# A graph network on one core: another order of the work ahead of its first layer

## The edit

TensorE's order becomes: both halves of the node projection, the edge counts in a bank of their own, the edge sums in three parts (high 0, high 1, low 0, low 1, high 2, low 2) in another bank, the front of the first layer (transposes of `nodes` and the product with `mixT`), then the edge projection. SyncE loads `x` and the `Wn` units ahead of the edge features and waits for nothing of the bias rows. These go through ScalarE's DMA queue, with two writes in place of six, and VectorE splits them ahead of the one-hots. There are fewer filling products. Most of the removed lines that only moved are left out here.

```diff
@@ -41,7 +41,8 @@
 PRELUDE = 4
-EDGE_CUTS = [0, EC // 2, EC]
+EDGE_CUTS = [0, 6, 12, EC]
+EDGE_PARTS = len(EDGE_CUTS) - 1
 def place(u):
...
-W_START, W_WEIGHTS, W_HOTS, W_NORM, W_PROB, W_BLOCK, W_COPY, W_B1 = 8, 12, 8, 10, 4, 12, 2, 6
+W_START, W_WEIGHTS, W_NORM, W_PROB, W_BLOCK, W_COPY, W_B1 = 6, 3, 10, 4, 12, 2, 6
...
@@ -248,33 +249,14 @@
...
+            sp.dma_start(x[:, :], x_in).then_inc(sem("x_in"), 16)
+            load(0, place(0), 0)
             sp.dma_start(edge_idx[:, EC:2 * EC], dst_in).then_inc(sem("dst_in"), 16)
             sp.dma_start(edge_idx[:, 0:EC], src_in).then_inc(sem("src_in"), 16)
-            sp.dma_start(x[:, :], x_in).then_inc(sem("x_in"), 16)
...
             load(1, place(1), 1)
-            sp.wait_ge(sem("row_parts"), 1)
...
             load(2, place(2), 2)
-            sp.wait_ge(sem("row_scratch"), 96)
...
+            for i in range(EDGE_PARTS):
+                load_edges(i)
             for j in range(REGION):
                 if j < PRELUDE:
...
                 load(PRELUDE + j, j * UNIT, j)
+                if j == 0:
+                    load(3, place(3), 3)
+                    sp.dma_start(cols[:, :], cols_in).then_inc(sem("cols_in"), 16)
+                    sp.dma_start(blka[:, :], blka_in).then_inc(sem("blka_in"), 16)
+                    sp.dma_start(blk[:, :], blk_in).then_inc(sem("blk_in"), 16)
             load_vectors("c1")
...
+            def edge_counts():
+                for k in range(EC):
+                    mm = pe.matmul(G[0][:, 0:P], dst_hot[:, k, :], src_edge[:, k, 0:P], start=(k == 0), stop=True,
+                                   skip_group_check=True)
+                mm.then_inc(sem("cnt_psum"), 1)
             def edge_sums(i, low=False):
                 for k in range(EDGE_CUTS[i], EDGE_CUTS[i + 1]):
-                    o, moving = (P, features_low) if low else (0, src_edge)
-                    mm = pe.matmul(G[0][:, o:P + DE], dst_hot[:, k, :], moving[:, k, :],
+                    mm = pe.matmul(A[2][:, 0:DE], dst_hot[:, k, :],
+                                   features_low[:, k, :] if low else src_edge[:, k, P:P + DE],
                                    start=(k == 0 and not low), stop=True, skip_group_check=True)
                 return mm
+            def edge_highs(i):
+                pe.wait_ge(sem("features_high"), i + 1)
+                edge_sums(i)
+            def edge_lows(i):
+                pe.wait_ge(sem("features_low"), i + 1)
+                return edge_sums(i, low=True)
...
             keep_warm(A[3], W_WEIGHTS)
-            products(U_WN, A[0], actT, KC, 0, HALF, range(4), halves_of_actT(1))
...
             pe.wait_ge(sem("constants"), 2)
-            pe.wait_ge(sem("rows_ready"), 32)
-            add_row(A[0], "bn", 0, HALF).then_inc(sem("node_proj"), 1)
+            for half in range(2):
+                products(U_WN, A[half], actT, KC, half, HALF, range(KC), None if half else halves_of_actT(1))
+            for half in range(2):
+                pe.wait_ge(sem("rows_ready"), 32)
+                add_row(A[half], "bn", half * HALF, HALF).then_inc(sem("node_proj"), 1)
+            pe.wait_ge(sem("one_hots"), 2)
+            edge_counts()
+            edge_highs(0)
+            edge_highs(1)
+            edge_lows(0)
             pe.wait_ge(sem("cnt"), 1)
-            pe.transpose(T[0][:, 0:P], cnt[:, :], ident[:, :]).then_inc(sem("graph_T"), 1)
+            pe.transpose(G[1][:, 0:P], cnt[:, :], ident[:, :]).then_inc(sem("graph_T"), 1)
+            edge_lows(1)
+            edge_highs(2)
+            pe.wait_ge(sem("cntT"), 1)
+            pe.matmul(A[3][:, 0:P], onesf[:, :], cntT[:, :], start=True, stop=True)
+            pe.wait_ge(sem("blka_in"), 16)
+            pe.matmul(A[3][:, P:P + 2 * H1], blka[:, 0:P], blka[:, P:P + 2 * H1], start=True, stop=True
+                      ).then_inc(sem("wlr_psum"), 1)
+            edge_lows(2).then_inc(sem("edge_sums"), 1)
+            def fronts(l):
+                for half in range(2):
+                    pe.wait_ge(sem("nodes"), 2 * l + (half + 1))
+                    for c in range(HC):
+                        cc = half * HC + c
+                        mm = pe.transpose(T[half][:, c * P:(c + 1) * P], nodes[:, cc * P:(cc + 1) * P], ident[:, :])
+                    mm.then_inc(sem("actT_psum"), 1)
+                    for c in range(HC):
+                        cc = half * HC + c
+                        mm = pe.matmul(G[half][:, c * P:(c + 1) * P], nodes[:, cc * P:(cc + 1) * P], mixT[:, :],
+                                       start=True, stop=True)
+                    mm.then_inc(sem("agg_psum"), 1)
+            pe.wait_ge(sem("mixT"), 1)
+            fronts(0)
             pe.wait_ge(sem("edge_sum"), 1)
-            pe.transpose(T[1][:, 0:P], edge_sum[:, 0:P], ident[:, :])
-            pe.transpose(T[1][:, P:2 * P], edge_sum[:, P:2 * P], ident[:, :]).then_inc(sem("graph_T"), 1)
...
+            pe.transpose(A[1][:, 0:P], edge_sum[:, 0:P], ident[:, :])
+            pe.transpose(A[1][:, P:2 * P], edge_sum[:, P:2 * P], ident[:, :]).then_inc(sem("graph_T"), 1)
             pe.wait_ge(sem("edge_sumT"), 1)
+            pe.wait_ge(sem("degB"), 1)
+            pe.wait_ge(sem("wlr"), 1)
             arrived(U_WE, U_WE)
             for c in range(KC):
                 for k in range(2):
...
-            with pe.Fori(0, LAYERS) as l:
+            layer(0)
+            with pe.Fori(1, LAYERS) as l:
+                fronts(l)
                 layer(l)
@@ -878,23 +879,33 @@
                 u = slice(j * UNIT, (j + 1) * UNIT)
                 act.copy(highs_r[:, u], ring[:, u]).then_inc(sem("weight_high"), 1)
+            act.dma_start(rows_f, rows_in).then_inc(sem("rows_in"), 16)
             copy_actT(0)
-            for i in range(2):
+            act.wait_ge(sem("row_parts"), 1)
+            at = col = 0
+            for g in range(2):
+                act.dma_start(scratch[:, at:at + ROW_LEN[g]].rearrange("j (p c) -> p j c", c=ROW_COLS[g]),
+                              parts[:, :, col:col + ROW_COLS[g]]).then_inc(sem("row_scratch"), 16)
+                at += ROW_LEN[g]
+                col += ROW_COLS[g]
+            act.wait_ge(sem("row_scratch"), 32)
+            for g in range(2):
+                act.dma_start(row3[ROW_BASE[g]:ROW_BASE[g] + 3, 0:ROW_LEN[g]],
+                              scratch[:, g * ROW_LEN[0]:g * ROW_LEN[0] + ROW_LEN[g]]).then_inc(sem("rows_ready"), 16)
+            for i in range(EDGE_PARTS):
                 k = slice(EDGE_CUTS[i], EDGE_CUTS[i + 1])
                 act.wait_ge(sem(f"edges{i}_in"), 16)
                 act.copy(src_edge[:, k, P:P + DE], features[:, k, :]).then_inc(sem("features_high"), 1)
-            act.wait_ge(sem("cnt"), 1)
-            act.copy(edge_sum[:, :], G[0][:, P:P + DE]).then_inc(sem("edge_sum"), 1)
+            high_part(0, 0)
+            act.wait_ge(sem("wlr_psum"), 1)
+            act.copy(degB[:, :], A[3][:, 0:P]).then_inc(sem("degB"), 1)
+            act.copy(wlr[:, :], A[3][:, P:P + 2 * H1]).then_inc(sem("wlr"), 1)
+            act.wait_ge(sem("edge_sums"), 1)
+            act.copy(edge_sum[:, :], A[2][:, 0:DE]).then_inc(sem("edge_sum"), 1)
             act.wait_ge(sem("graph_T"), 2)
-            act.copy(edge_sumT[:, :, :].rearrange("p k n -> p (k n)"), T[1][:, 0:2 * P]
+            act.copy(edge_sumT[:, :, :].rearrange("p k n -> p (k n)"), A[1][:, 0:2 * P]
                      ).then_inc(sem("edge_sumT"), 1)
-            high_part(0, 0)
...
             high_part(0, 2)
...
             step(v.tensor_copy(colf[:, :], iota_i[:, P:2 * P]))
+            v.wait_ge(sem("rows_in"), 16)
+            step(v.tensor_copy(parts[:, 0, :], rows_f[:, :]))
+            step(v.tensor_tensor(rows_r[:, :], rows_f[:, :], parts[:, 0, :], ALU.subtract))
+            step(v.tensor_copy(parts[:, 1, :], rows_r[:, :]))
+            step(v.tensor_tensor(rows_f[:, :], rows_r[:, :], parts[:, 1, :], ALU.subtract))
+            v.tensor_copy(parts[:, 2, :], rows_f[:, :]).then_inc(sem("row_parts"), 1)
...
+            v.wait_ge(sem("ident"), 1)
+            v.tensor_copy(identb[:, :], ident[:, :]).then_inc(sem("identb"), 1)
+            def low_part(l, j):
+                v.wait_ge(sem("weight_high"), REGION * l + (j + 1))
+                u = slice(j * UNIT, (j + 1) * UNIT)
+                v.tensor_tensor(lows_r[:, u], ring[:, u], highs_r[:, u].bitcast(F32), ALU.subtract
+                                ).then_inc(sem("weight_low"), 1)
+            def feature_low(i):
                 k = slice(EDGE_CUTS[i], EDGE_CUTS[i + 1])
                 v.wait_ge(sem("features_high"), i + 1)
                 v.tensor_tensor(features_low[:, k, :], features[:, k, :], src_edge[:, k, P:P + DE].bitcast(F32),
                                 ALU.subtract).then_inc(sem("features_low"), 1)
...
+            def copy_nodes(half):
+                v.wait_ge(sem("node_proj"), half + 1)
```

(53 more changed lines are left out.)

## What the kernel has to compute

```python
nodes = x @ Wn.T + bn                       # 128 x 768
edge_proj = edge_features @ We.T + be       # edge_features: 2176 x 256
for l in range(3):
    msgs = nodes[src] + nodes[dst] + edge_proj
    agg = segment_sum(msgs, dst, 128)
    h = concatenate([nodes, agg]) @ W1[l].T + b1[l]
    h = relu(layernorm(h) * ln_g[l] + ln_b[l])
    nodes = h @ W2[l].T + b2[l] + nodes
# then self-attention over the nodes, and three graph attention networks
```

## The kernel as it stood

| | |
|---|---|
| time, median of 3 | 277.38 us (276.24 to 278.02) |
| the profiled execution | 276.67 us, its span 274.9 us |
| busy share of the span | TensorE 90%, VectorE 77%, ScalarE 44%, GpSimd 5% |
| chain that ended last, by engine | TensorE 37%, VectorE 32%, DMA 10%, issue 8%, ScalarE 6% |
| DMA | 58.48 MB, 213 GB/s over the span |
| mean granted TensorE clock | 0.986 of full speed |

### Its profile

How to read it: one execution, slowest core, us unless ns; L and a number is a source line. 1 busy time by engine, 2 the same in 40 slices (tenths; PEclk the granted TensorE clock), 3 DMA queues, 4 the chain that set the end, 5 groups by cost and what they waited for, 6 DMA issues and landing times.

```text
span 274.9 us, 3838 instructions
## 1 busy us (share of the span) xinstructions
PE 247.5 (90%) x1332; PEld 190.0 (69%) x1343; DVE 211.8 (77%) x448; ACT 122.0 (44%) x173; POOL 14.5 (5%) x32
## 2 busy tenths in 40 slices
PE   7896899899999999899994989999999999989980
PEld 3483789589958995785773858765574688859850
DVE  4744799698969896999998687887343527989965
ACT  3410777548753965316552203771232226637100
POOL 4012220000000000000000000000000000000000
PEclk9999999999999999999997999999999999999996
DMA  6969998976696579999639435008063009100001
GB/s 213 410 154 331 421 416 311 318 269 232 236 369 214 211 287 364 420 420 416 271 102 419 170 111 232 2 0 325 0 231 114 0 4 379 77 0 2 0 1 57
DMA packets 12491, 58.48 MB, mean 213 GB/s; under 512 B 2679, under 2 KB 3127, under 8 KB 12087
## 3 DMA queue, kind: packets, MB, share of 16 engines
q1 hardware_dynamic: 12476, 58.30, 56.4%
HBM read 57.82 MB, written 0.47 MB: 212 GB/s over the span
## 4 chain that ended last, share of the span: by engine, by line
PE 37%; DVE 32%; DMA 10%; issue 8%; ACT 6%; SPq 3%; POOL 1%; DVEq 1%; POOLq 0%; ACTq 0%
DMA ring<-in_stream 6%; PE bank L425 6%; DVE highs L1318 5%; DVE lows L1123 5%; DVE nodes L1285 4%; PE bank L567 4%; PE bank L560 4%; PE bank L562 3%; PE bank L462 3%; PE bank L463 3%; PE bank L465 3%; DMA region<-in_rows 2%; DMA row_parts<-parts 2%; POOL rstd L379 1%; DVE lows L1318 1%
## 5 line engine op out<-in xcount | busy, mean ns | idle before, releaser
L1123 DVE TENSOR_TENSOR lows<-ring,highs 128x1536 fp32r<-128x1536 f32 x30 | 51.6, 1752 | 1.5 <-ACT highs L879 1.1
L879 ACT CAST highs<-ring 128x1536 fp32r<-128x1536 f32 x30 | 42.6, 1484 | 9.6 <-DMA ring<-in_stream 9.6
L560 PE MATMUL bank<-highs,act_parts 128*128 128x384 f32 x108 | 38.1, 353 | 1.5 <-ACT act_parts L927 0.9
L562 PE MATMUL bank<-lows,act_parts 128*128 128x384 f32 x108 | 36.3, 336 | 0.0
L403 PE MATMUL bank<-warm 128*128 128x512 bf16 x127 | 32.9, 401 | 2.3 <-POOL warm L360 1.3
L425 PE MATMUL bank<-ring,actT 128*128 128x384 f32 x72 | 25.0, 493 | 0.9 <-DMA ring<-in_stream 0.9
L403 PEld LDWEIGHTS bank<-warm 128*128 128x128 bf16 x136 | 13.3, 102 | 15.9 <-issue 3.3
L560 PEld LDWEIGHTS bank<-highs,act_parts 128*128 128x128 f32 x108 | 20.3, 188 | 4.8 <-issue 2.6
L946 ACT CAST lows<-ring 128x1536 fp32r<-128x1536 f32 x14 | 20.2, 1483 | 7.3 <-PE bank L412 5.9
L567 PE MATMUL bank<-highs,act_parts 128*128 128x384 f32 x108 | 20.7, 336 | 0.0
L562 PEld LDWEIGHTS bank<-lows,act_parts 128*128 128x128 f32 x108 | 20.3, 188 | 0.0
(11 more groups left out here) (226 smaller groups left out, 438.9 us busy)
## 6 DMA issues: line engine op xcount, KB each, us to landing
ring<-in_stream SPq DMA_DIRECT2D x65, 768.0 KB, 7.0
ring<-in_edge SPq DMA_DIRECT2D x1, 1152.0 KB, 9.0
ring<-in_edge SPq DMA_DIRECT2D x1, 1024.0 KB, 5.6
region<-in_att SPq DMA_DIRECT2D x1, 1024.0 KB, 4.7
att_c<-in_att SPq DMA_DIRECT2D x1, 768.0 KB, 16.3
pair<-in_att SPq DMA_DIRECT2D x1, 768.0 KB, 8.4
region<-in_att SPq DMA_DIRECT2D x1, 768.0 KB, 6.4
x<-in_x SPq DMA_DIRECT2D x1, 384.0 KB, 3.6
```

What stands on the lines that cost most here:

```text
L560: pe.matmul(bank_[:, 0:HALF], high, highs_r[:, b:b + HALF], start=(k == 0), stop=False)
L562: pe.matmul(bank_[:, 0:HALF], high, lows_r[:, b:b + HALF], start=False, stop=False)
L879: act.copy(highs_r[:, u], ring[:, u]).then_inc(sem("weight_high"), 1)
L1123: v.tensor_tensor(lows_r[:, u], ring[:, u], highs_r[:, u].bitcast(F32), ALU.subtract).then_inc(sem("weight_low"), 1)
```

## On the chip

Change in run time: +5.9%.

| | before | after |
|---|---|---|
| median of 4 runs each | 277.69 us | 293.50 us |
| ratio of after to before | | 1.0588 (95% interval 1.0557 to 1.0619) |
| profiled span | 274.9 us | 292.4 us |
| mean granted TensorE clock | 0.986 | 0.942 |
| first half of the first layer's first projection, end of its row product | 42.4 us | 59.2 us |

The changed kernel is slower by 15.8 us. The last row of the table holds all of it: by that point the kernel is 16.8 us late, and it stays so to the end (the spans differ by 17.5 us).

The account below looks back on a forecast made before the run. Ahead of the first layer a hand-over of latencies, not throughput, bounds the kernel; without SyncE's wait that stage ends near 35.3 us in place of 38.3, and about 3 us stay: 277.4 - 3 = 274.4 us, between 271.0 and 278.5.

Parts of the forecast that it names:

- the old durations for write and read: Bias rows through DRAM on their own queue: write 4.1 us, done by 12; read 5 us, back by 17.
- The first steps: Bias rows on their own queue, before the write to DRAM: loaded at 5 us, split by 6.5.
- The other side: Slower case: small row packets beside full traffic, 8 us write, 8 read; TensorE stalls to 23; about 281 us; slower, chance 0.16.
- one stall of 5 us: TensorE, in order, stalls once at the row product: projection done near 12 us, rows read by 17.
- masks 2.5: VectorE's masks ahead of the first layer, after two weight lows of 3.5 us: 2.5 us.
- the edge term: VectorE's 1.6 us step ahead of the first layer, to start near 30 us where it started at 33.1.
- the rest of the new order: VectorE sets the pace from 17 us; edge sums end near 24, the stage near 35.3 in place of 38.3.
- the third low: Third low part of the weights, after the sums over nodes: 1.75 us, ending near 35.3 in place of 38.3.
- 3 us come out of it: Gain ahead of the first layer, to stay to the kernel's end as later layers keep pace: about 3 us.
- the stream does not stop: SyncE's loads continue though edge sums end near 24 us: seven units are queued until about 27.

## Review

### Why the prediction was wrong

The prediction was 274.4 us (271.0 to 278.5) on the ground that the rows would be back at 17 us; the kernel took 293.5 us.

**The main cause.** The bias rows' way through DRAM takes to 28.5 us. Their write consists of 768 packets of 88 and 108 B on ScalarE's queue. SyncE's queue now holds packets of up to 6 KB without a break; the first short packet moves about 3 us after issue, and from then on the two queues pass one packet each (543 to 543 from 11 to 18 us): 14.5 us, where the same two writes took 2.8 us once SyncE held its loads back. TensorE stood 13.7 us and ScalarE 15.4 us in line behind that transfer. With both engines taken out of that line (the node projection's bias left out, ScalarE's edge copies ahead of its wait) and the write nearly as slow (13.8 us), the kernel took 276.4 us in place of 293.5 us.

**The step that failed: the old durations for write and read.** The prediction put the rows "written back by 12 and read by 17 (the last two steps at their old durations of 4.1 and 5 us)". The first steps were right: the rows were in at 4.8 us (5 forecast) and split at 6.2 us (6.5). The write then took 14.5 us, the read 6.9. The old write had been timed while the engines moved 65 and 29 GB/s, in the very hole that the change removes. The duration was taken from a condition that the change abolishes.

**The other side, named but sized too small.** "8 us for the write and 8 for the read", a stall to 23 us and about 281 us. The mechanism was right, the write 6.5 us too short; and that sentence reckoned with neither ScalarE nor the clock.

**Left out: ScalarE's place in line.** ScalarE issues the rows' read and so waits for their write, with the edge copies behind. With TensorE's wait alone removed the kernel still took 284.6 us; freeing ScalarE as well gave the other 8.2 us.

**Left out: the clock.** The prediction saw one stall of 5 us and no change of clock. Over 13.7 us without work the granted clock fell to the lower level at about 19.5 us, and it rose only at about 36.5 us. Filled with products, the same wait cost 3.9 us less (289.6 us). A second fall, from about 50.3 to 57 us, after two waits of TensorE for VectorE, was not in that run's reach: the half projection that ends the stage took 7.1 us from its last wait (52.1 to 59.2), where the kernel before took 5.6 (36.8 to 42.4). The Trainium skill (TensorE: Matmul & The Clock Gate, part 1) describes idle arrays falling to half clock; this trace agrees with 0.50. These parts overlap and do not add up with the others.

**A term sized too small: "masks 2.5".** VectorE's masks and small copies, now ahead of the second weight low, took 6.0 us in the changed kernel and 2.1 in the kernel before; they run beside GpSimd's fills and copies. From 44.7 to 47.1 us they are the chain that ended last, and the product they hold up was ready at 44.2 us. An estimate from these rows: with the old durations the edge term would have started about 3 us sooner.

**Right in its times, in part by luck: the rest of the new order.** With both engines out of the line the edge term started at 30.5 us (near 30 forecast) and the third low ended at 35.3 us (35.3). But the forecast came to 30 with TensorE held for the rows to 17 us and masks of 2.5 us; here nobody waited for the rows, the edge sums ended at 21.5 us and not 24, and the masks and copies took 4.5 us. Two errors offset each other. Nor did 3 us come out of it, only 0.5% (ratio 0.9953). After waits of 1.7 and 2.2 us for VectorE, TensorE was granted the lower clock from about 32.7 to 39.5 us, and from its last wait to the end of the half projection it took 7.5 us (33.8 to 41.3) where the kernel before took 5.6 (36.8 to 42.4, a wait of 0.6 included).

**Wrong, without weight: "the stream does not stop".** It did, from 31 to 40 us, since the edge sums ended at 39.9 us in place of 24. From 28.5 to 60 us no transfer stands in the chain that ended last.

### What to carry to other kernels

A transfer of many short packets is to be costed by the packets it must share each DMA engine with, not by its bytes and not by its duration in a quiet stretch: here about 0.21 us for each short packet of an engine beside packets of 5 to 6 KB, and 3 us before the first, 14.5 us in all against 2.8. Count also the engines that carry it: read back as short runs into three rows, the same bytes seem to have had about three of the 16, and took 22 us. When a change closes a gap in the DMA traffic, look at what had been travelling in that gap. An engine that issues such a transfer and waits for it takes everything behind that wait along; put the wait behind work that is ready, on the issuing engine as much as on the consuming one.

### What else the runs showed

VectorE's small operations became slow where they now fall beside GpSimd's. Timeline of the kernel after, VectorE and GpSimd:

```profile
41.14 1.65 DVE L1161 TENSOR_SCALAR region<-cnt 128x128 f32<-128x128 f32 x1
42.82 0.85 DVE L1162 TENSOR_SCALAR region<-cnt_self 128x128 f32<-128x128 f32 x1
43.70 2.01 DVE L1164 CAST mask<-region 128x512 bf16<-128x512 f32 x2
45.64 1.47 DVE L1171 COPY bd<-blk 64x64 f32<-64x64 f32 x4
```

```profile
41.32 1.39 POOL L370 MEMSET region<- 128x1536 f32 x1
42.77 3.63 POOL L377 COPY region<-wlr 64x768 f32<-64x768 f32 x4
```

In the kernel before the same four steps took 0.23, 0.23, 0.76 and 0.84 us, when GpSimd was idle: 2.1 us in all, now 6.0. The 1.65 us operation ends at 42.79 us, just behind the fill that ends at 42.71. The other runs separate it. In the changed kernel and five of the six kernels made from it, this operation starts while the fills run, takes 1.64 to 1.66 us and ends 0.07 to 0.08 us behind the second fill. In the sixth, where neither engine stood in line for the rows, it starts at 24.36 us, just behind the fills (to 24.34), and takes 0.23 us, as before; the next ones, beside GpSimd's copies from 24.41 us, are slow again (0.73 and 2.01 us). The Trainium skill (SBUF — State Buffer, section on who interferes with whom) says that VectorE's copies, casts and operations with a scalar may need a port pair that GpSimd locks for a whole instruction; these ends fit that. The new order puts the four steps ahead of the second weight low and right behind the edge sums, which also release GpSimd's fills. No run moved them, so what the kernel would gain by it is not measured.
